# A graph attention kernel: the limiting operation of the last chunk takes a spread zero as a second tensor instead of a second scalar

## What was changed

In every second step of the last chunk of each round VectorE computes min(slot + a, 0), where a is one number per partition. Before, both operands beside the slot are scalars. After, the zero is a tensor: one element per partition of the identity matrix that is zero in all rows in use, read 500 times over. The slot, its 125 x 500 elements of 32 bits, the result and all waits are as before.

```diff
@@ -1455,7 +1455,8 @@
                 if bounded_by_dve(c, k):
                     op.then_inc(s["exponent_raw"], 1)
                     dve.wait_ge(s["exponent_raw"], g // GC * (NT // 2) + k // 2 + 1)
-                    op = v.tensor_scalar(slot, slot, asd[:, g // GC % 2, 0, k:k + 1], 0.0, ALU.add, ALU.min)
+                    zero = ident[0:P, P + 1:P + 2].to_broadcast([P, width(c)])
+                    op = v.scalar_tensor_tensor(slot, slot, asd[:, g // GC % 2, 0, k:k + 1], zero, ALU.add, ALU.min)
                 op.then_inc(s["exponent_ready"], 1)
```

## What the kernel has to compute

```python
def _gat_conv(x, src, dst, W, a_src, a_dst, b, n_nodes):
    h = x @ W
    alpha_s = h @ a_src
    alpha_d = h @ a_dst
    e = alpha_s[src] + alpha_d[dst]
    e = jnp.where(e > 0, e, NEG_SLOPE * e)
    m = jax.ops.segment_max(e, dst, num_segments=n_nodes)
    m = jnp.where(jnp.isfinite(m), m, 0.0)
    ex = jnp.exp(e - m[dst])
    s = jax.ops.segment_sum(ex, dst, num_segments=n_nodes)
    alpha = ex / (s[dst] + 1e-16)
    out = jax.ops.segment_sum(alpha[:, None] * h[src], dst, num_segments=n_nodes)
    return out + b
```

## Where the time went without the edit

| | |
|---|---|
| time, median of 3 | 2309.55 us |
| profiled execution: its time, its span | 2318.95 us, 2317.1 us |
| TensorE, busy | 1783.0 us (77%) |
| VectorE, busy | 1681.5 us (73%) |
| ScalarE, busy | 1224.6 us (53%) |
| GpSimd, busy | 1107.2 us (48%) |
| L1565, GpSimd, multiply by the adjacency, 375 times | 503.4 us, 1347 ns each |
| L1453, VectorE, exponent, 375 times | 316.8 us, 856 ns each |
| L1458, VectorE, limiting, 36 times | 35.3 us, 981 ns each |

### Profiler output for the unedited kernel

One profiled execution on the slowest core, in us unless ns is written; L12 is line 12 of the kernel. 1 busy time (PEld: TensorE's weight loads), 2 busy tenths in 40 slices (PEclk: granted clock), 3 DMA queues, 4 the chain that ended last, 5 costly groups with the idle time before them and its releaser, 6 DMA issues. The chain is left out here.

```text
span 2317.1 us, 34869 instructions
## 1 busy us (share of the span) xinstructions
PE 1783.0 (77%) x8596; PEld 855.2 (37%) x8597; DVE 1681.5 (73%) x4253; ACT 1224.6 (53%) x2361; POOL 1107.2 (48%) x1007
## 2 busy tenths in 40 slices
PE   2777776845888888888888885688968896889676
PEld 0222222522444344434444445334333333333244
DVE  7999995353665666666556654999889988998654
ACT  6777774122333333433333341599838993899411
POOL 0000000026666666666666652378927893689500
PEclk9999998977998999999888995699959996899877
DMA  5000001011111111111111113000000000000000
GB/s 164 0 0 0 0 0 68 1 51 27 31 36 29 30 30 33 30 29 34 29 29 29 32 34 91 1 0 1 0 1 1 1 0 1 1 1 1 14 1 15
DMA packets 29627, 50.61 MB, mean 22 GB/s; under 512 B 12820, under 2 KB 13826, under 8 KB 29054
## 3 DMA queue, kind: packets, MB, share of 16 engines
q0 software_dynamic: 17664, 18.12, 4.8%
q1 hardware_dynamic: 11890, 31.59, 4.4%
HBM read 36.58 MB, written 7.39 MB: 19 GB/s over the span
## 5 line engine op out<-in xcount | busy, mean ns | idle before, releaser
L800 POOL DMA_INDIRECT adj<-h_table,l_idx x544 | 556.6, 1023 | 308.9 <-issue 153.8
L990 DVE TENSOR_SCALAR adj<-adj,node_key 125x1024 f16<-125x1024 f16 x825 | 373.3, 495 | 344.6 <-PE psum L935 169.6
L1565 POOL TENSOR_TENSOR gat_ring<-gat_ring,adj 125x750 f32<-125x750 f32 (+2 forms) x375 | 503.4, 1347 | 202.0 <-ACT gat_ring L1630 197.4
L935 PE MATMUL psum<-adj,x_sb 125*128 125x512 f16 x1650 | 445.1, 413 | 141.8 <-DVE adj L990 131.9
L863 ACT ACTIVATE l_z<-psum 128x320 f32<-128x320 f32 x204 | 89.1, 437 | 463.9 <-PE psum L914 208.0
L1453 DVE SCALAR_TENSOR_TENSOR gat_ring<-x_sb,gat_node,psum 125x750 f32<-125x750 f32 (+2 forms) x375 | 316.8, 856 | 19.6 <-ACT x_sb L1592 9.5
L1627 ACT ACTIVATE gat_ring<-gat_ring,gat_node 125x750 f32<-125x750 f32 (+2 forms) x339 | 278.7, 822 | 68.0 <-DVE gat_ring L1453 64.2
L1703 PE MATMUL psum<-gat_ring,gat_hx 125*65 125x500 f32 (+1 forms) x500 | 263.5, 621 | 55.5 <-POOL gat_ring L1565 54.0
L935 PEld LDWEIGHTS psum<-adj,x_sb 125*128 125x128 f16 x1650 | 163.6, 104 | 360.2 <-DVE adj L990 173.0
L378 PE MATMUL psum<-col_hot,src_hot 128*128 128x500 bf16 x808 | 205.0, 375 | 110.2 <-DVE src_hot L307 89.3
L1421 DVE SCALAR_TENSOR_TENSOR psum<-adj,gat_node,psum 125x750 f32<-125x750 f16 (+1 forms) x276 | 257.1, 931 | 1.3
(11 more groups left out here) (247 smaller groups left out, 2071.2 us busy)
## 6 DMA issues: line engine op xcount, KB each, us to landing
adj<-h_table,l_idx POOLq DMA_INDIRECT x544
adj<-key_table SPq DMA_DIRECT2D x33, 250.0 KB
adj<-adj SPq DMA_DIRECT2D x3, 1662.5 KB
adj_saved<-adj SPq DMA_DIRECT2D x1, 3840.3 KB
adj<-adj_saved SPq DMA_DIRECT2D x5, 688.2 KB
x_sb<-in_x SPq DMA_DIRECT2D x1, 781.2 KB
x_saved<-x_sb SPq DMA_DIRECT2D x1, 781.2 KB
out<-x_sb SPq DMA_DIRECT2D x5, 156.2 KB
```

What stands on the lines that cost most here:

```text
L800: pool.indirect_dma_start(out=to[:, t, :], out_offset=None, in_=table[:, :], in_offset=bass.IndirectOffsetOnAxis(ap=index[:, t:t + 1], axi ...
L935: last = pe.matmul(psum[:, PAIR[half] + t, :], h_parts[:, k, :], select[0:P, k % SELECTS, t * GE:(t + 1) * GE], start=(k == 0), stop=(k == ...
L990: v.tensor_scalar(select[0:P, k % SELECTS, :], keys, node_key[:, k:k + 1], None, ALU.is_equal).then_inc(s_sel, 1)
L1565: pool.tensor_tensor(slot, slot, adj[:, k, cols(c)], ALU.mult).then_inc(s["weight_ready"], 1)
```

## A guess before measuring

GpSimd and what holds it up were taken to pace each round's last chunk; 5.3 us for 24 operations kept out longer plus near 1 us made 6 us slower, so 2315.5 us, range 2311.0 to 2319.5.

## Timing with the edit

The edit hardly moved the run time (+0.45%).

The kernel after takes 2320.03 us (median of 11 runs) against 2309.41 us for the kernel before (11 runs beside them): the ratio is 1.0045, 95% interval 1.0029 to 1.0062, so 0.45% or 10.6 us slower, with 6.7 to 14.3 us inside the interval.

A forecast was written before the change was run, and what follows sets the result against it.

The forecast's parts named there:

- reading two SBUF tensors would bring the same wait as the old form: Last chunk of a round: the changed operation still waits for GpSimd's multiplication and holds off the next, about 0.2 us per pair.
- the new form would be slower once it runs: Changed VectorE operation in the last chunk: 0.66 to 0.70 us for 500 elements, against 0.48 us before.
- GpSimd would be kept out 0.2 us longer each time: Last chunk: each changed operation keeps GpSimd out about 0.2 us longer, entered in the sum as 0.22 us.
- only some 24 of the 36 would count: Last chunks: some 24 of 36 operations on the path; in the first half GpSimd's later delay hides behind TensorE; 5.3 us.
- The sum of 6 us: Last chunks: 24 x 0.22 is 5.3 us, plus near 1 us for a few operations undisturbed while GpSimd is starved.
- The strongest way to the other side: Last chunk: new form doesn't lock GpSimd out, multiplication pairs fall to 2.10 us, time 2305 us; faster given 0.08.
- 24 x 0.2 = 4.8 us: Last chunks, if GpSimd isn't locked out: some 24 pairs of multiplications give back 0.2 us each.
- The rival that VectorE's own longer time is the cause: Last chunk, from the experiments: VectorE is the slow link, 0.26 us more work per pair is all; no chance given.

## Afterwards

### Why the prediction was right in direction and too small

The main cause of the measured slowdown: the limiting operation and GpSimd's multiplication take turns at SBUF, both before and after. The new form holds GpSimd off longer (0.505 us at the longest, against 0.26 us), and GpSimd is the slow link of these chunks. GpSimd's multiplications there took 8.5 us longer in sum, 0.235 us for each of the 36 limiting operations; the three last chunks grew by 9.9 us and the kernel by 10.6 us (2309.41 to 2320.03, with 6.7 to 14.3 us inside the interval). With the zero read from PSUM the same operation never waited (735 ns each time) and the kernel took 2299.99 us, against 2305.52 us for the kernel before beside it.

- That reading two SBUF tensors would bring the same wait as the old form: right. The median went from 1052 to 1314 ns, 0.26 us more, like the shortest. The Trainium skill (SBUF — State Buffer, "Who interferes with whom") names both forms as ones that contend with GpSimd, one-source operations such as `tensor_scalar` in a mode that uses both ports, and operations with two SBUF inputs; the trace agrees by these medians against shortest runs of 479 and 737 ns. The same page has the loser blocked fully, and for the whole instruction. Here GpSimd's longest multiplication was 0.26 and 0.505 us above the shortest, some 0.23 us less than the whole of VectorE's instruction, so the measured block is shorter than the page's.
- That the new form would be slower once it runs: right, and a little under-sized. It was put at 0.66 to 0.70 us from operations of two tensors on other shapes; it took 0.737 us, against 0.479 us for the old one.
- That GpSimd would be kept out 0.2 us longer each time (0.22 in the sum): it was 0.235 us on average.
- That only some 24 of the 36 would count, since GpSimd's delay in the first half would hide behind TensorE's work for the chunk before: this is the step that failed, and the largest error. The second and third rounds each grew by 2.88 us, 0.24 us for every one of their 12 operations. In the first half of the second round's chunk the thirteen multiplications that took 15.35 us took 16.92 us, 1.57 us more, and GpSimd's idle time behind them was 0.23 us in either kernel, so nothing was made up there. Why nothing is made up was not tested; that a ring of five slots holds too little finished work for it is an explanation that fits.
- Not foreseen: in the first round TensorE's granted clock was 0.62 and 0.81 in two stretches of 3 us, so partly 1.2 instead of 2.4 GHz (some 3.4 us of the six, worked out from these two shares), where the kernel before had 1.00. Fourteen matmuls took 8.06 us in place of 6.46 us, and the round grew by 4.16 us, 1.3 more than the others.
- The sum of 6 us was therefore too low: 24 x 0.22 + 1 against 36 x 0.235 + 1.3 = 9.8 us. The measured time lies 0.5 us above the top of the range, 2319.5 us. Without the 1.3 us that came with the lower clock, the chunks' growth (3 x 2.88 = 8.6 us) would have led to 2318.2 us, inside the range and still well over the sum.
- The strongest way to the other side, that the new form would leave GpSimd alone and give 2305 us, didn't happen. With the zero in PSUM, where GpSimd is left alone, the kernel was 5.5 us faster than before (0.7 to 9.9 us inside the interval) and the chunks 5.85 us shorter. That the forecast's 24 x 0.2 = 4.8 us lies close is partly luck: it was 36 x 0.16, a count too low and a price too high.
- The rival that VectorE's own longer time is the cause is refuted: 0.257 us more of VectorE work per pair that touches no SBUF lengthened the chunks of the second and third round by 0.2 us each, not 2.9. Nor does it matter that one element is read over and over: a dense tensor gave 1310 ns and 113.47 us for the three chunks, against 1314 ns and 113.64 us.

Open: why the clock falls in the first round, and so whether its 1.3 us belong to the change. TensorE had waited 0.41 and 0.49 us for GpSimd in the two pairs of steps just before, against 0.15 and 0.23 us in the kernel before. But in the second round of the kernel after it waited 0.41 and 0.49 us as well, with the granted clock at 1.00 throughout, and the kernel with one more VectorE operation in PSUM had the dip (0.54 over 3 us) after waits of 0.15 and 0.23 us. These waits alone don't explain it. The waits in the first round and in the second, both after:

```profile
1647.84 2.16 PE L1704 MATMUL psum<-gat_ring,gat_hx 125*65 125x500 f32 x4 [0.41 <-POOL gat_ring L1566]
1650.48 1.05 PE L1704 MATMUL psum<-gat_ring,gat_hx 125*65 125x500 f32 x2 [0.49 <-POOL gat_ring L1566]
```

```profile
1893.66 2.15 PE L1704 MATMUL psum<-gat_ring,gat_o 125*65 125x500 f32 x4 [0.41 <-POOL gat_ring L1566]
1896.30 1.05 PE L1704 MATMUL psum<-gat_ring,gat_o 125*65 125x500 f32 x2 [0.49 <-POOL gat_ring L1566]
```

### What to carry to other kernels

An operation of VectorE that shares the access to SBUF with a busy GpSimd costs twice: its own wait, and the time that GpSimd is kept out, which counts in full where GpSimd sets the pace. Look for it as a VectorE duration of two values (0.48 and 1.05 us here) and as one long GpSimd instruction among equal ones; then price the change by how much longer the operation runs undisturbed (0.26 us here), times every occurrence, and take off only what a trace shows to be made up. The form that reads one tensor from SBUF and its second operand from PSUM was slower on VectorE (0.735 against 0.479 us) and still the faster choice here, by 0.23% (0.03% to 0.43% inside the interval).

### What the runs showed of the hardware

- A two-tensor operation of 500 32-bit elements took 0.737 us with both tensors in SBUF and 0.735 us with the second in PSUM; only with the first did VectorE and GpSimd wait for each other (medians 1.314 and 0.735 us, longest multiplication 1.569 and 1.147 us).
- A GpSimd instruction's recorded duration includes its wait for VectorE: the same multiplication is recorded as 1.065 us undisturbed, and at the longest as 1.325 us where the limiting operation takes 0.479 us by itself and as 1.569 us where it takes 0.737 us. GpSimd is thus held up for 0.26 and 0.505 us, some 0.23 us less than the operation's whole duration.
